# An attention and mixture-of-experts kernel: the experts' transposing transfers move from SyncE's queue to ScalarE's

**Profile.** One profiled execution on the slowest core, in us unless ns is written; L12 is line 12 of the kernel. 1 busy time (PEld: TensorE's weight loads), 2 busy tenths in 40 slices (PEclk: granted clock), 3 DMA queues, 4 the chain that ended last, 5 costly groups with the idle time before them and its releaser, 6 DMA issues.

```text
span 601.1 us, 14291 instructions
## 1 busy us (share of the span) xinstructions
PE 546.2 (91%) x3900; PEld 418.2 (70%) x3901; DVE 465.3 (77%) x1277; ACT 285.0 (47%) x521; POOL 184.2 (31%) x162
## 2 busy tenths in 40 slices
PE   6999999687774779999999999999999999998992
PEld 5777777587772647776777777777777777775771
DVE  6899996899999677867777777867777777866671
ACT  3999899364364223434443433434343443433340
POOL 4000000007778763232232423223242323324222
PEclk9999999876776789999999999999999999999897
DMA  7957721768864875545554443535344343425110
GB/s 302 405 215 291 273 102 72 247 206 251 291 246 158 264 204 110 111 76 87 74 85 75 66 81 69 83 72 87 72 76 84 62 78 53 73 47 72 26 28 0
DMA packets 68490, 79.30 MB, mean 132 GB/s; under 512 B 42849, under 2 KB 54881, under 8 KB 66273
## 3 DMA queue, kind: packets, MB, share of 16 engines
q1 hardware_dynamic: 55152, 61.47, 34.7%
q0 software_dynamic: 13296, 17.32, 16.5%
HBM read 41.26 MB, written 29.11 MB: 117 GB/s over the span
## 4 chain that ended last, share of the span: by engine, by line
PE 77%; DVE 14%; DMA 3%; issue 3%; ACT 1%; SPq 1%; POOL 0%; DVEq 0%; ACTq 0%; POOLq 0%
PE ps L1595 31%; PE ps L1617 19%; PE ps L1619 10%; PE ps L1437 5%; PE ps L1445 5%; PE ps L1455 5%; DMA zin<-zsplit 2%; DVE bn_st L827 2%; PE ps L1417 2%; DVE x L1156 2%; DVE ps L1142 1%; DVE newton L782 1%; DVE w_split L820 1%; DVE wts L782 1%; PE ps L1433 1%
## 5 line engine op out<-in xcount | busy, mean ns | idle before, releaser
L1595 PE MATMUL ps<-zin,w_split 128*128 128x256 f16 (+1 forms) x1872 | 202.5, 268 | 11.6 <-DMA zin<-zsplit 11.1
L1595 PEld LDWEIGHTS ps<-zin,w_split 128*128 x1872 | 174.5, 100 | 35.6 <-issue 13.6
L563 POOL DMA_INDIRECT out<-wkv_sb,meta x71 | 110.6, 1558 | 261.8 <-ACT wkv_sb L749 248.9
L1617 PE MATMUL ps<-w_split,hhi 128*128 x568 | 171.2, 379 | 2.2 <-DVE yv L1279 1.3
L728 ACT ACTIVATE hhi<-hx 128x512 f16<-128x512 f32 (+1 forms) x156 | 91.5, 592 | 132.2 <-DVE hx L1291 131.7
L1291 DVE SCALAR_TENSOR_TENSOR hx<-ps,l_scale,b_scaled 128x512 f32<-128x512 f32 (+1 forms) x156 | 106.2, 698 | 18.7 <-PE ps L1595 10.4
L1619 PE MATMUL ps<-w_split,hlo 128*128 x568 | 113.1, 273 | 0.0
L544 POOL DMA_INDIRECT rows_by_expert<-rows,idx x64 | 66.8, 1043 | 146.2 <-ACT rows L669 123.9
L1298 DVE SCALAR_TENSOR_TENSOR hlo<-hx,hhi 128x512 f16<-128x512 f32 (+1 forms) x156 | 99.5, 638 | 6.4 <-ACT hhi L728 0.3
L1619 PEld LDWEIGHTS ps<-w_split,hlo 128*128 128x128 f16 x568 | 55.6, 98 | 61.1
L749 ACT ACTIVATE wkv_sb<-yv,meta 128x256 f32<-128x256 f32 x71 | 36.1, 508 | 107.0 <-DVE yv L1279 101.1
(11 more groups left out here) (189 smaller groups left out, 554.0 us busy)
## 6 DMA issues: line engine op xcount, KB each, us to landing
w_split<-w SPq DMA_DIRECT2D x14, 1024.0 KB, 8.4
rin<-rows_by_expert SPq DMA_DIRECT2D x32, 272.0 KB, 2.7
x_ring<-x SPq DMA_DIRECT2D x16, 512.0 KB, 4.8
q_transposed<-qt_ring SPq DMA_DIRECT2D x8, 512.0 KB, 3.0
qt_ring<-q_transposed SPq DMA_DIRECT2D x8, 512.0 KB, 5.4
out<-x SPq DMA_DIRECT2D x8, 512.0 KB, 6.5
rows_by_expert<-pad_rows SPq DMA_DIRECT2D x9, 272.0 KB, 11.2
w_stage<-w SPq DMA_DIRECT2D x2, 1024.0 KB, 7.4
```

Source lines behind the costliest of these rows:

```text
L563: g.indirect_dma_start(out=out, out_offset=bass.IndirectOffsetOnAxis(ap=meta[:, u, h, E:E + 1], axis=0), in_=y[:, u % 2, h], in_offset=Non ...
L1595: ins = t.matmul(ps[:, k, h * TS:h * TS + W].rearrange("p (a n) -> p a n", n=P), w, zin[:, u % 2, 0:halves(j), zz], start=(n == 0), stop=( ...
L1617: t.matmul(ps[:, 4 + h], hhi[u % 2][:, c, h * P:(h + 1) * P], both, start=(c == 0), stop=False)
```

**Old kernel.**

| quantity | value |
|---|---|
| time, median of 3 runs | 603.32 us |
| profiled execution: its time / its span | 602.88 us / 601.1 us |
| TensorE busy | 546.2 us (91%) |
| VectorE busy | 465.3 us (77%) |
| ScalarE busy | 285.0 us (47%) |
| TensorE idle before layer 1, waiting for `zin` | 11.1 us in 4 waits |
| transposing transfer: issue, least / median / most | 1.19 / 1.41 / 2.27 us |
| transposing transfer: issue to landing, median | 3.7 us |

**Reference program.**

```python
x = x + linear_attention(layernorm(x), Wq, bq, Wk, bk, Wv, bv)   # 8 heads, feature map elu + 1
xf = layernorm(x)
probs = softmax(xf @ gate_w.T)                        # 8 experts
scores, idx = top_k(probs, 2); scores /= sum(scores)
h = relu(einsum('td,ehd->teh', xf, w1) + b1)          # hidden 1024
expert_out = einsum('teh,edh->ted', h, w2) + b2       # 256
x = x + sum over the two chosen experts of score * expert_out
```

**Modification.**

`turn_rows`, which waits for VectorE's remainder and for layer 1 of the tile two before and then issues the transposing DMA, moves from SyncE's program to ScalarE's. For the first two tiles it stands after the last group's normalisation, for all others directly behind the rounding of the same tile, ahead of the previous tile's high half. On SyncE it stood three tiles behind the row loads.

```diff
 # SyncE
-            for k in range(2):
-                turn_rows(0, k)
...
-            staged(sp, NT, [(lambda i, u: None if early(RING * i + u, 2) else load_rows(i, u), 0), (turn_later, 3)],
+            staged(sp, NT, [(lambda i, u: None if early(RING * i + u, 2) else load_rows(i, u), 0)],
                    turn=RING, alike=PAIRS, head=FIRST,
                    then={4: lambda: padding(range(2)), 5: lambda: padding(range(2, 4)),
                          6: lambda: padding(range(4, 6)), 7: last_padding})
 # ScalarE
+            def first_turns(i, u):
+                if last_group(i, u):
+                    turn_rows(0, 0)
+                    turn_rows(0, 1)
...
+            def turn_rows(i, u):
+                j = RING * i + u
+                act.wait_ge(zlo, j + 1)
+                act.sem_inc(act_go, 1)
+                if early(j, 1):
+                    act.wait_ge(logit_psum, NG - 1)
+                if not early(j, 2):
+                    act.wait_ge(l1_psum, 4 * (j - 1))
+                act.sem_inc(act_go, 1)
+                H = halves(j)
+                act.dma_start(zin[:, u % 2, 0:H].rearrange("p h c n -> p (h c) n"),
+                             zsplit[:, u % 2, 0:H].rearrange("p h c -> p (h c)"),
+                             transpose=True).then_inc(turned[u % 2], 16)
...
-            written_out(NG, [(roundings2, 1), (z2t_copy, 1), (gap_in_time, 2), (first_split, 1), (normalise2, 1), (squares2, 1)])
+            written_out(NG, [(roundings2, 1), (z2t_copy, 1), (gap_in_time, 2), (first_split, 1), (normalise2, 1), (first_turns, 1), (squares2, 1)])
...
+            def turn_later(i, u):
+                if not early(RING * i + u, 2):
+                    turn_rows(i, u)
...
-            staged(act, NT, [(split_once, 0), (hi_part, 1), (meta_copy, 0), (weigh, 2)],
+            staged(act, NT, [(split_once, 0), (turn_later, 0), (hi_part, 1), (meta_copy, 0), (weigh, 2)],
```

More of the change, by code:

```diff
@@ L429, in load_rows @@
                              scratch[dyn(r, H * P)].rearrange("(p h) r -> p (h r)", p=P)).then_inc(rows_in[u], 16)
[L431 to L449, removed]
             def store_x2(i, u):
```

**Estimate beforehand.** The prediction took TensorE to bound the kernel where the change acts, and summed 603.3 + 2.0 (first tile) - 2.8 (third tile) + 2.0 (single tiles) = 604.5 us, range 600.0 to 610.0 us.

**After the run.** The kernel now needs 3.0% more time.

The changed kernel takes 622.11 us (621.18 to 622.77, 4 runs) against 603.7 us before (603.27 to 604.08, 4 runs, one more than in the section on the kernel before): ratio 1.0305, 95% interval 1.029 to 1.032. It is 18.4 us slower, outside the predicted range of 600.0 to 610.0 us. The profiled execution took 621.53 us, with a span of 619.8 us.

What follows compares the result with a forecast made beforehand.

Steps and rivals of the forecast that it cites:

- I add 0.5 us for sharing the transfer engines: First tile: SyncE's bias and next row loads go ahead of the first two transfers; an estimated 0.5 us loss.
- The 1.55 us for issuing behind the normalisation: First tile: ScalarE issues the first two transfers only after normalising, 1.55 us later, lost in full.
- the 2.8 us: Third tile: gain counted from ScalarE's earlier issue, limited because the next tiles hang on VectorE, which starts 2 us late.
- the at most 5.8 us: Third tile: most that could come back, if the 4.15 us wait and the slow matmuls were recovered whole.
- VectorE has 0.5 us to spare before the next result; nothing is lost: Loop: the 1.4 us issue ends about 0.4 us after the high half's present start; VectorE's slack absorbs it, loss zero.
- instead of 0.4 us: Loop: the issue was to end about 0.4 us after the point where ScalarE now starts the high half.
- 2.0 us for a high half that comes 1.2 us late: Seven single tiles: issue delays the high half about 1.2 us and, through VectorE, the next rounding; 2.0 us lost in all.

**Why the prediction was wrong.**

**The main cause.** The change lets SyncE's loads overtake the first two transposing transfers. SyncE's program no longer stops to wait for them, so it sends the 1 MB bias load and three row loads of 272 KB at once, and these fill the 16 DMA engines when the transfers arrive on ScalarE's queue: in the 3.8 us after the first issue, SyncE's loads and GpSimd's scatters took 99% of the engines' time, and the transfers moved nothing. The first transfer took 14 us from issue to use instead of 4.3 us, and TensorE, which has nothing else to do there, waited 14.39 us instead of 4.50 us. With SyncE made to wait for the two transfers before those loads, and nothing else changed, the wait was 4.20 us and the kernel took 608.5 us against 602.47 us before: 6.0 us too much are left of 18.4 us. With only the row loads made to wait, and the bias still ahead, the wait was 10.11 us and the time 613.32 us, so both loads share in it. With only the first two transfers moved, the kernel took 615.92 us against 602.47 us.

**The step that failed: "I add 0.5 us for sharing the transfer engines".** The mechanism was named; its size was not read from anything. The kernel before had rows that would have warned of more: its DMA view gives SyncE's queue, which then carried little but the transfers, 64.3% of the engines for 4.3 us, and the bias load landed 6.9 us after its issue. Bias and rows together are 1.8 MB. The wait behind them cost 9.9 us.

The Trainium skill, "DMA: Bandwidth & Descriptors", section "Issuing engines are not separate DMA queues", says that transfers started by different engines run on the same 16 DMA engines and interleave. The trace agrees for the stretch from 201 us on, in which the queues of SyncE, ScalarE and GpSimd all moved data. From the first issue to TensorE's start the transfers' queue held 28.6% of the engines' time instead of the 59.4% it had when SyncE held those loads back.

**The 1.55 us for issuing behind the normalisation was not lost.** The prediction let ScalarE issue the first transfer only after its normalising instructions. It issued it at 197.19 us, while these, which stand earlier in its program, ran until 199.17 us. Counted from the start of the experts' rounding, this is as early as SyncE did it.

**The third tile: right at the place, but the 2.8 us were not kept.** The prediction expected its transfer, which SyncE sent 3.7 us late behind padding stores, to go out at once. It is issued when the remainder is ready, and TensorE's wait falls from 4.15 to 2.62 us. With SyncE's loads made to wait for the first two transfers it falls to 0.38 us, and the 48 matmuls behind it take 5.42 us instead of 7.01 us. The granted clock tells these apart: behind the wait of 4.15 us it averaged 0.76 of full speed, as part of the stretch ran at the lower of its two levels (1.2 GHz), and behind the wait of 0.38 us it was 1.00 (2.4 GHz). So the at most 5.8 us that were named, 4.15 us of waiting and 1.6 us of slow matmuls, were nearly all there to be had. The prediction kept 2.8 us of them, as VectorE sets the pace of the next tiles. In fact nothing stayed. In that run layer 1 of the third tile started 5.67 us earlier than before: 3.8 us by the shorter wait and 1.5 us by the tiles ahead of it, whose first 84 matmuls took 10.61 us instead of 12.14 us at a mean clock of 0.88 instead of 0.76. Layer 1 of tile 9 started 0.54 us later than before. In the changed kernel, too, the 2.9 us that TensorE made up at the third tile were gone by tile 9.

**The step "VectorE has 0.5 us to spare before the next result; nothing is lost" failed in two places.** The first is tiles 5 to 9. In the kernel before VectorE waits there for layer 2's results 0.3 us at the most, against 0.94 and 0.73 us in the next two tiles, so it has little to spare. (The row tables are done by then; their last step is at 241 us, beside tile 4.) From the rounding of tile 5 to that of tile 10 the kernel before takes 52.5 us and the changed kernel 55.0 us. With all transfers left on SyncE and ScalarE held by useless copying, the longer of two trials, it was 54.9 us, so it is the holding of ScalarE that costs VectorE these 2.5 us, and not the other queue. On TensorE, layer 1 of tile 9 in the changed kernel has lost 2.2 us since tile 0. The second is the loop. There the high half was delayed by 0.54 us instead of 0.4 us, and VectorE could not use all of its 0.57 us: 0.2 us between the hidden layer's end and the result were left, yet the result started 0.17 us later, and a tile takes 10.56 us instead of 10.43 us. TensorE does not see it at first, as its tile lands early, but it has lost 1.4 us by the single tiles. That the delay of the high half makes the longer loop tile is argued from the timeline; the copying that was tried moved the high half by 0.38 us only and did not lengthen it.

The same section of the Trainium skill says that the time an engine spends on starting a transfer is usually small beside the transfer. Here it is 1.39 us beside 3.6 us to landing, both medians, and on ScalarE, whose next step VectorE waits for, it cost time.

**The single tiles.** The prediction counted 2.0 us for a high half that comes 1.2 us late there. From layer 1 of the first single tile to the end the changed kernel's trace loses 2.2 us. Three other traces with these transfers on ScalarE lose 1.1 to 2.0 us, the longer copying alone 1.6 us and the shorter 0.45 us. The direction is borne out; that 2.0 us came out so nearly is in part luck.

**What stays open:** that the overtaking loads cause the wait is shown by holding them back, but not what held the transfers in detail. They did not interleave with the loads before 201 us, and from 203 to 204 us, with both transfers still under way, the engines moved 37 GB/s against 277 GB/s in the 3.8 us before 201 us. And in the trace of the changed kernel 2.9 us are lost before the change acts, in the attention stage. In the traces of the runs this offset lies between -0.1 and 2.5 us, and 13 runs of the kernel before spread over 3.2 us (601.24 to 604.44). No run isolates that offset.

**What to carry to other kernels.**

Moving a transfer off a queue also moves everything that stood behind it: ask what the old queue will now send earlier, and whether it meets the transfer on the shared DMA engines. In this kernel the order of one queue kept 1.8 MB of loads that TensorE was not yet waiting for behind 0.5 MB that TensorE was waiting for. And an engine with half its time idle is not free to issue: look at what its next step is, and how much the engine that waits for that step has to spare in each stage.

**What the runs showed of the hardware.**

- ScalarE's transfer issue did not wait for the arithmetic ahead of it in the program to finish: in the changed kernel it began at 197.19 us, 0.4 us before the second of four activations that precede it, and ran beside them for 1.37 us.
- Behind the overtaking loads the issue itself held ScalarE for longer: the second transposing transfer took 6.33 us to issue in the changed kernel, 5.44 us with the bias alone ahead, and 1.26 us with all those loads held back.
- 0.46 MB of transposing transfers are 1823 packets (about 250 bytes each on average); the loads beside them moved 1.67 MB in 463 packets (3.6 KB on average). Beside such loads they took 14.2 us instead of 4.1 us, and for the first 3.8 us none of them moved.
- TensorE ran the third tile's 48 matmuls in 7.01 us at a mean granted clock of 0.76 after 4.15 us of waiting, and in 5.42 us at 1.00 after 0.38 us.
